# The first batch's norm and one weight split move into the heads of the self attention; heads issue fewer transfers

**Trace summary.** The page is one execution under the profiler, slowest core; times in us unless marked ns, Lnnn a source line. Parts: engine busy times, 40 slices in busy tenths (PEclk is TensorE's granted clock), DMA queues, the critical chain, the costliest instruction groups (busy, mean ns, idle before and its releaser), DMA issues. The chain is left out here.

```text
span 2970.8 us, 53510 instructions
## 1 busy us (share of the span) xinstructions
PE 2721.8 (92%) x20496; PEld 1998.9 (67%) x20496; DVE 1830.0 (62%) x3098; ACT 1305.4 (44%) x2497; POOL 1521.2 (51%) x1420
## 2 busy tenths in 40 slices
PE   7999699999983899969999999999986989799999
PEld 6888577777762677745665666666545767678777
DVE  5443477777755756437777777777738887453453
ACT  1122266666653334316666666666642333122222
POOL 0000388888874444308888888888873443000000
PEclk9999799999995999979999999999987989899999
DMA  6553444444437898622323222232314330412210
GB/s 240 215 214 143 116 131 127 123 130 131 128 84 184 205 218 233 209 95 72 87 73 86 74 80 80 73 87 73 85 48 130 100 96 36 156 36 100 100 36 36
DMA packets 215197, 346.98 MB, mean 117 GB/s; under 512 B 37760, under 2 KB 122368, under 8 KB 214944
## 3 DMA queue, kind: packets, MB, share of 16 engines
q1 hardware_dynamic: 214944, 343.56, 39.2%
HBM read 215.48 MB, written 126.89 MB: 115 GB/s over the span
## 5 line engine op out<-in xcount | busy, mean ns | idle before, releaser
L788 DVE TENSOR_REDUCE cross_shift<-cross_mx 128x1 f32<-128x1024 f32 x512 | 590.2, 1210 | 129.3 <-PE cross_mx L578 129.3
L718 ACT ACTIVATE cross_weights<-cross_et 128x512 f32<-128x512 f32 x1024 | 536.9, 600 | 215.9 <-PE cross_et L604 209.2
L757 POOL TENSOR_TENSOR cross_chain<-cross_chain,cross_weights 128x1024 f32<-128x1024 f32 x192 | 456.5, 2409 | 0.0
L784 DVE CUSTOM_DVE_ANT_0 self_mx<-self_mx,self_tri 128x128 f32<-128x128 f32 (+7 forms) x512 | 372.2, 781 | 62.8 <-PE self_mx L578 55.8
L578 PE MATMUL cross_mx<-cross_k_stack,cross_q_stack 97*128 97x512 f32 x1024 | 366.5, 440 | 21.4 <-DMA cross_k_stack<-len_mask 19.4
L757 POOL TENSOR_TENSOR cross_chain<-cross_weights 128x1024 f32<-128x1024 f32 x128 | 312.4, 2441 | 134.8 <-ACT cross_weights L718 134.8
L718 ACT ACTIVATE self_weights<-self_et 128x512 f32<-128x512 f32 x576 | 296.2, 607 | 176.6 <-PE self_et L604 176.3
L604 PE MATMUL cross_et<-cross_q_stack,cross_k_stack 99*128 99x512 f32 x1024 | 332.4, 405 | 0.9 <-ACT cross_weights L718 0.6
L747 POOL TENSOR_TENSOR self_pair<-self_weights 128x896 f32<-128x896 f32 (+3 forms) x256 | 329.2, 1307 | 0.0
L578 PEld LDWEIGHTS cross_mx<-cross_k_stack,cross_q_stack 97*128 97x128 f32 x1024 | 167.0, 193 | 130.3 <-DVE cross_shift L788 67.3
L621 PE MATMUL cross_acc<-cross_weights,cross_v 128*32 128x256 f32 x4096 | 250.7, 386 | 0.0
(11 more groups left out here) (242 smaller groups left out, 4847.1 us busy)
## 6 DMA issues: line engine op xcount, KB each, us to landing
self_k_stack<-k_split SPq DMA_DIRECT2D x192, 128.0 KB
self_q_stack<-q_split SPq DMA_DIRECT2D x192, 128.0 KB
cross_k_stack<-k_split SPq DMA_DIRECT2D x192, 128.0 KB
cross_q_stack<-q_split SPq DMA_DIRECT2D x192, 128.0 KB
proj_raw<-in_xt SPq DMA_DIRECT2D x16, 1024.0 KB, 8.3
v_heads<-proj_v_batch SPq DMA_DIRECT2D x8, 2048.0 KB, 8.7
q_split<-proj_stage0hi SPq DMA_DIRECT2D x16, 512.0 KB, 3.6
q_split<-proj_stage0lo SPq DMA_DIRECT2D x16, 512.0 KB, 5.2
```

The costliest lines, as they stand in the source:

```text
L718: act.activation(pt[n % 2][buffer][:, at:at + width], scored(n, k)[:, 0:width], ACT.Exp, scale=SCALE)\
L757: pool.tensor_tensor(chain[n % 2][c][:, :], so_far[:, :], pt[n % 2][i][:, :], ALU.add).then_inc(sum_done, 1)
L784: dve.tensor_tensor_reduce(out=scores(n, j, 0, end), in0=scores(n, j, 0, end), in1=tri_sb[:, S - end:S], scale=-1.0, scalar=3e38, op0=ALU.add,
L788: dve.tensor_reduce(out, scores(n, j, 0, S), AX.X, ALU.max, negate=True).then_inc(mx_read, 1)
```

**Old kernel.**

| what | us |
|---|---|
| median of 3 runs (lowest, highest) | 2981.85 (2979.92, 2982.62) |
| the profiled execution's own time | 2972.53 |
| its span | 2970.8 |
| PE busy | 2721.8 (92%) |
| DVE, ACT, POOL busy | 1830.0, 1305.4, 1521.2 |
| PE busy in 900 to 1000, clock 0.67 | 54.88 of 100 |
| PE busy in 1000 to 1100, clock 0.98 | 93.64 of 100 |

**Reference program.**

```
x, ctx: (4, 1024, 512) f32; 16 heads of 32; L0 = decoder layer, L1 = attention on the context
def _mha(x, kv, Wq, Wk, Wv, mask, causal):
    m = mask[:, None]
    Q = einsum('bsd,hdk->bhsk', x, Wq) * m;  K, V from kv in the same way
    energy = einsum('bhsk,bhtk->bhst', Q, K)
    lengths = sum(energy[:, :, 0, :] != 0, axis=-1)
    energy = where(cols >= lengths, -inf, energy)          # and the causal mask
    return einsum('bhst,bhtk->bhsk', softmax(energy / sqrt(dk)), V) * m   # heads side by side
mask0 = 1.0 - all(x == 0, axis=2)
x1 = _layernorm(x + _mha(x, x, Wq1, Wk1, Wv1, mask0, causal=True), ln1_g, ln1_b)
mask1 = 1.0 - all(x1 == 0, axis=2)
x2 = _layernorm(x1 + _mha(x1, context, Wq2, Wk2, Wv2, mask1, causal=False), ln2_g, ln2_b)
z = maximum(x2 @ fc1_w.T + fc1_b, 0.0) * mask0
x3 = _layernorm(x2 + (z @ fc2_w.T + fc2_b) * mask0, ln3_g, ln3_b)
out = x3 + softmax(x3 @ ctx.T) @ ctx
```

**Change tried.**

`attend` gets an optional argument with which the self attention also does the first batch's norm: 8 row tiles, tile c begun at head 20 + 5c and spread over eight heads. For each, PE turns z (head offset 0) and x1 (offset 5) through the three `et` banks, which the two new uses share in turn with the scores. ACT does two sums of absolute values, one scaling and one copy; DVE the multiply by 1/den, the residual, the moments and the low half; POOL the three small operations, gain and shift. Wq of the second projections is loaded at heads 4 to 7 and split at heads 10 to 14. The tensors that hold the first batch's split x1 and split Wq live from before the self attention to the end of `norm_project`, which drops its prologue: its batch 0 starts with products. There the context source of batch 0 and its key mask are loaded at once, and POOL masks both halves before its first step.

In both attention stages each head's q and k stacks are loaded with 4 transfers in place of 6, and z is stored with 1 in place of 4; the bytes are the same.

```diff
-def attend(nc, stage, causal, ident, tri, scr, z_t, den):
+def attend(nc, stage, causal, ident, tri, scr, z_t, den, norm=None):
+    BASE = {20 + 5 * c: c for c in range(NC)} if norm else {}
+        def beside(n, later):
+            return BASE.get(n - later)
+        def bank_order():
+            yield "row", 0
+            for n in range(HEADS):
+                for k in range(NE):
+                    if k == FIRST and n + 1 < HEADS:
+                        yield "row", n + 1
+                    if k == FIRST and norm and n == 18:
+                        yield "den", 0
+                    if k == FIRST and beside(n, 0) is not None:
+                        yield "z", beside(n, 0)
+                    if k == FIRST and beside(n, 5) is not None:
+                        yield "x1", beside(n, 5)
+                    yield n, k
@@ sync, load and store
-                for r, part in enumerate((0, 0, 1)):
-                    sp.dma_start(f32(kst[u][r * DK:(r + 1) * DK, :]), k_rows[part][n, :, :]).then_inc(qk_in[u], 16)
-                for r, part in enumerate((0, 1, 0)):
-                    sp.dma_start(f32(qst[u][r * DK:(r + 1) * DK, :]), q_rows[part][n, :, :]).then_inc(qk_in[u], 16)
+                sp.dma_start(f32(kst[u][0:DK, :]), k_rows[n, 0, :, :]).then_inc(qk_in[u], 16)
+                sp.dma_start(f32(kst[u][DK:3 * DK, :]), k_rows[n, :, :, :]).then_inc(qk_in[u], 16)
+                sp.dma_start(f32(qst[u][0:2 * DK, :]), q_rows[n, :, :, :]).then_inc(qk_in[u], 16)
+                sp.dma_start(f32(qst[u][2 * DK:3 * DK, :]), q_rows[n, 0, :, :]).then_inc(qk_in[u], 16)
...
-                for r in range(HPG):
-                    sp.dma_start(rows[r, :, :], acc_sb[n % 2][r * DK:(r + 1) * DK, 0:2 * P]).then_inc(z_out[n % 2], 16)
+                sp.dma_start(rows, acc_sb[n % 2][:, 0:2 * P]).then_inc(z_out[n % 2], 16)
@@ tensor, after turn_max of each head
+                c = beside(n, 0)
+                if c is not None:
+                    pe.wait_ge(z_in, 16 * (c + 1))
+                    bank_free("z", c)
+                    for d in range(ND):
+                        last = pe.transpose(bank_of("z", c)[:, d * P:(d + 1) * P], z[:, d, :], ident[:, :])
+                    last.then_inc(z_turned, 1)
+                c = beside(n, 5)
+                if c is not None:
+                    pe.wait_ge(x1_done, c + 1)
+                    bank_free("x1", c)
+                    for d in range(ND):
+                        last = pe.transpose(bank_of("x1", c)[:, d * P:(d + 1) * P], x[c % 2][:, d * P:(d + 1) * P], ident[:, :])
+                    last.then_inc(x1_turned, 1)
@@ gpsimd
+                if beside(n, 2) is not None:
+                    norm_offset(beside(n, 2))
+                if beside(n, 4) is not None:
+                    norm_gain(beside(n, 4))
                 if causal:
                     for i in TILES[0]:
                         cut(n, i)
                     add_pair(n, 0)
+                    if beside(n, 4) is not None:
+                        norm_shift(beside(n, 4))
@@ norm_project, sync
-            for c in range(2):
-                load_tile(0, c)
...
+            load_tile(1, 0)
+            sp.dma_start(sel_sb[:, :, :], sel).then_inc(consts_in, 16)
+            sp.dma_start(iota_sb[:, :], iota).then_inc(consts_in, 16)
+            load_w(0)
             sp.dma_start(g_sb[:, :], g_row.partition_broadcast(P)).then_inc(norm_in, 16)
             sp.dma_start(b_sb[:, :], b_row.partition_broadcast(P)).then_inc(norm_in, 16)
+            load_keep(0, 0)
+            load_source(0, 0)
             load_tile(1, 1)
             load_keep(0, 1)
+            load_source(0, 1)
+            load_w(1)
@@ norm_project, tensor
             turn_den()
-            pe.wait_ge(rden_done, 1)
-            for c in range(NC):
-                turn_z(0, c)
-                if c >= 4:
-                    turn_x1(0, c - 4)
             for b in range(B):
                 for j in range(STEPS):
                     step(b, j)
```

More of the change, by code:

```diff
@@ L18 @@
 from contextlib import ExitStack
+from dataclasses import dataclass
 import numpy as np
@@ L389, in attend @@
     E_BANKS = 3
-    READY = 3
+    READY = 5 if norm else 3
     EARLY = ((0, 1), (2, 3), (7,)) if causal else ((0,), (1,), (2,), (3,))
@@ L448, in attend @@
         tri_sb = s.sb("tri", [P, S]) if causal else None
+        if norm:
+            w_raw = s.sb("w_raw", [P, ND, D])
+            x = [s.sb(f"x{i}", [P, D]) for i in range(2)]
+            z = s.sb("z", [P, ND, P])
+            abs_out = s.sb("abs", [P, D])
+            g_sb, b_sb = s.sb("gain", [P, D]), s.sb("shift", [P, D])
+            abs_sum = [s.sb(f"abs_sum{i}", [P, 2]) for i in range(2)]
+            stats = [s.sb(f"stats{i}", [P, 6]) for i in range(2)]
+            mv = [s.sb(f"mv{i}", [P, 2]) for i in range(2)]
+            rs = [s.sb(f"rs{i}", [P, 4]) for i in range(2)]
+            neg_half, minus = s.sb("neg_half", [P, 1]), s.sb("minus", [P, 1])
+            den_sb = s.sb("den", [H, S])
+            rden = s.sb("rden", [P, NC, H])
         mx = [s.wide(f"mx{i}") for i in range(2)]
@@ L467, in attend @@
         z_out = [s.sem(f"z_out{i}") for i in range(2)]
+        if norm:
+            w_in, w_hi_done, w_lo_done = s.sem("w_in"), s.sem("w_hi_done"), s.sem("w_lo_done")
+            norm_in, x_in, z_in = s.sem("norm_in"), [s.sem(f"x_in{i}") for i in range(2)], s.sem("z_in")
+            den_in, den_turned, rden_done = s.sem("den_in"), s.sem("den_turned"), s.sem("rden_done")
+            abs_done, keep0_done = s.sem("abs_done"), s.sem("keep0_done")
+            abs1_done, keep1_done = s.sem("abs1_done"), s.sem("keep1_done")
+            z_turned, zn_done, y_done = s.sem("z_turned"), s.sem("zn_done"), s.sem("y_done")
+            stats_done, mv_done, ve_done = s.sem("stats_done"), s.sem("mv_done"), s.sem("ve_done")
+            rstd_done, negated, offset_done = s.sem("rstd_done"), s.sem("negated"), s.sem("offset_done")
+            xn_done, gained, x1_done = s.sem("xn_done"), s.sem("gained"), s.sem("x1_done")
+            x1_turned, x1t_hi, x1t_lo = s.sem("x1_turned"), s.sem("x1t_hi"), s.sem("x1t_lo")
+            x1_out, mask_out = [s.sem(f"x1_out{i}") for i in range(2)], s.sem("mask_out")
+        def beside(n, later):
+            return BASE.get(n - later)
         def mx_order():
@@ L482, in attend @@
         for b, group in enumerate(mx_order()):
-            for x, tile in enumerate(group):
-                place[tile], number[tile], freed[tile] = (b % 2, x * HALF), len(number), last_in[b % 2]
+            for e, tile in enumerate(group):
+                place[tile], number[tile], freed[tile] = (b % 2, e * HALF), len(number), last_in[b % 2]
             last_in[b % 2] = len(number)
@@ L490, in scores, with bank_of @@
             return mx[buffer][:, at + a:at + z]
[L492 to L498, removed]
-        def turned(n):
[L502 to L509, removed]
+        def bank_order():
[11 more added lines that the diff above has]
+                    yield n, k
+        users = list(bank_order())
+        user_number = {user: i for i, user in enumerate(users)}
+        def bank_of(*user):
+            return et[user_number[user] % E_BANKS]
+        def turned(n):
+            return bank_of("row", n)[0:NC, 0:P]
         def weights(n, i, a, z):
@@ L519, in _ @@
         def _(sp):
-            q_rows = [q_split[part, :, :].rearrange("(n k) s -> n k s", k=DK) for part in range(2)]
-            k_rows = [k_split[part, :, :].rearrange("(n k) s -> n k s", k=DK) for part in range(2)]
+            q_rows = q_split.rearrange("t (n k) s -> n t k s", k=DK)
+            k_rows = k_split.rearrange("t (n k) s -> n t k s", k=DK)
             def load(n):
@@ L543, in store, with load_tile, norm_rows @@
                 rows = z_t[n // H, n % H * DK:(n % H + 1) * DK, :].rearrange("d (r x) -> r d x", r=HPG)
-                for r in range(HPG):
-                    sp.dma_start(rows[r, :, :], acc_sb[n % 2][r * DK:(r + 1) * DK, 0:2 * P]).then_inc(z_out[n % 2], 16)
+                sp.dma_start(rows, acc_sb[n % 2][:, 0:2 * P]).then_inc(z_out[n % 2], 16)
                 sp.dma_start(den[n, :].rearrange("(r x) -> r x", r=HPG), acc_sb[n % 2][0:P:DK, 2 * P:]).then_inc(z_out[n % 2], 16)
+            def load_tile(c):
+                if c >= 2:
+                    sp.wait_ge(x1_out[c % 2], 16 * (c // 2))
+                    sp.wait_ge(x1_turned, c - 1)
+                    sp.wait_ge(abs1_done, c - 1)
+                sp.dma_start(x[c % 2][:, :], norm.x_rows[0, c * P:(c + 1) * P, :]).then_inc(x_in[c % 2], 16)
+                wait(sp, y_done, c)
+                sp.dma_start(z[:, :, :], z_t[0, :, row_block(c, True)].rearrange("(g p) s -> p g s", p=P)).then_inc(z_in, 16)
+            def norm_rows(n):
+                if 4 <= n < 8:
+                    sp.dma_start(w_raw[:, n - 4, :], norm.wq[(n - 4) * P:(n - 3) * P, :]).then_inc(w_in, 16)
+                if n == 12:
```

(166 more changed lines are left out.)

178 lines of the change are left out of this document (85 added, 93 removed).

**Effect.** The edit cost 16.5% of the run time.

| | before | after |
|---|---|---|
| median of 4 runs, us | 2980.89 | 3469.86 (3456.41 to 3489.71) |
| span of the profiled execution, us | 2970.8 | 3454.7 |
| mean granted clock | 0.948 | 0.899 |

The ratio is 1.165, with a 95% interval of 1.159 to 1.171: the kernel is 16% slower. The forecast was 2933 us.

The account below looks back on a forecast made before the run. PE was taken to bound the heads, with the other engines' new work in their slack. A gain of 59 us, less 12, plus 2, made 49 us off 2981.85: 2933 us, range 2918 to 2952.

Parts of the forecast that it names:

- Fewer transfers give nothing inside the heads; 2 us for fills and last stores.: Both attentions: PE bounds the heads, so fewer transfers gain only 2 us, from shorter fills and last stores.
- What PE gets more in the heads is 7 us, with 5 us of short stalls: 12 us.: Self attention heads: tile turns 6.3 us, turned denominators about 1, plus 5 for stalls on shared score banks; 12 us lost.
- The 94 us from the turned denominators to the first K product become 35, a gain of 59 us.: Second projections' start: Q products some 28 us, low clock some 4, ACT's wait about 3 remain of 94; gain 59 us.
- The masking of both source halves: Second projections' start: 5.5 us per half on POOL, ahead of its first norm step; ACT then waits about 3 us.
- The strongest way to the other side: Self attention: POOL and DVE work slows each other, 1.7 us in each of 43 heads, 73 us; about 2995 us.

**Why the prediction was wrong.**

The forecast was 2933 us, 49 us faster; measured was 3469.86 us against 2980.89, a ratio of 1.165.

**"Fewer transfers give nothing inside the heads; 2 us for fills and last stores." This step failed, and it is the main cause.** It counted transfers and bytes, and took PE's 199.69 busy us of 200 as a bound that fewer transfers can't touch. But the merged loads of q and k are another kind of transfer: their source has the outer dimension 2 (high and low) over 32 rows. With them and the single store of z, and no norm work in the heads, the kernel took 3507.5 us against 2992.12; PE's waits for the q and k loads were 283.7 us in the self attention and 120.0 us in the cross attention, against 18.5 and 19.4 before. With the six loads of before put back in the changed kernel it took 3040.5 us, ratio 1.017. With as many transfers as in the change, as many bytes and the same targets, but a source of 64 rows in one dimension (so that the low halves were other data), it took 3042.75 us. So the shape of the source costs some 429 of the 489 us by the medians (3469.86 less 3040.5; 440 by the ratios), and merging as such costs and gives nothing. In the self attention the v load behind the merged loads landed after 13.0 us, against 2.4 before and 3.6 with the source in one dimension, while the mean DMA share between 500 and 700 fell from 0.47 to 0.25. For over half of that stretch the share stood at 0.11 to 0.15, which is the work of two of the 16 engines; one such stretch moved 52 GB/s. That is what the rule of the Trainium skill ("DMA: Bandwidth & Descriptors", section "Why a DMA increments its semaphore by 16 and not by 1") gives for an outer dimension of 2, and the traces agree with it. The bound then moved from PE to the loads: a head of the self attention takes 956.5 / 64 = 14.9 us in place of 8.9.

**"What PE gets more in the heads is 7 us, with 5 us of short stalls: 12 us." The first part held, the stalls were mis-sized.** A turned z or x1 tile costs PE 0.60 us. But with the transfers of before and the norm among the heads the self attention was 667.1 us against 567.4, 100 us more. Missing from the sum were the norm's own transfers, above all the eight stores of the key mask, of 512 bytes each in pieces of 4. Put alone into the kernel before, eight such stores cost 72 us (3055.58 against 2983.49 us). With one contiguous row of 4 KB (ones, not the mask computed) in their place, the changed kernel with the transfers of before went from ratio 1.014 to 0.994, some 59 us, and its self attention took from 319.2 to 925.5, 606.3 us, 61 less. That still is 39 us more than before, in place of 12. Of these, 11.6 us are waits for loads (1.3 before) and 8.2 us waits of PE for DVE, which were not there before; the rest was not resolved.

**"The 94 us from the turned denominators to the first K product become 35, a gain of 59 us." Nearly right.** They became 38.2 us. The masking of both source halves took POOL 15.51 us and not the 11 assumed, and ACT waited 12.3 us for POOL's first norm step behind it, as was named. PE itself waited 4.84 and 2.45 us for DVE, whose multiply came behind its own split of the source (5.0 and 4.0 us), so the delay reached PE over DVE and not over ACT. Of the 55.7 us gained, 47.6 are left at the first load of the cross attention, where 59 were entered; where the other 8 went was not resolved.

**The strongest way to the other side was the wrong one.** It was POOL and DVE slowing each other in the heads, 73 us. In the changed kernel POOL was busy 104.99 us of 200 and had time to spare; the heads stood for loads. With the old transfers and without the stores of the mask, all of the norm's work among the heads lengthened the self attention by 39 us and not by 73. The chance of 0.03 for slower and the range of 2918 to 2952 rested on engine time alone, with no price for any transfer.

What the change gives when its transfers are set right is therefore small. With the old loads and stores, and one row of ones in place of the eight stores of the mask, it took 2964.28 us against 2983.49, a ratio of 0.994 (0.992 to 0.996), or 17 to 19 us. By stages its trace gives 48 us at the second projections less 39 in the heads, 9 us; the trace of before is of an execution below its median, and the rest of the difference is not placed.

**What to carry to other kernels.**

Before transfers are merged, look at the outermost dimension of both sides and not only at their number or bytes. Here, with [2, 32, 1024] into 64 partitions, the load behind it landed some 10 us later than with 32 and 32 rows apart; with [64, 1024] it was about 1 us later. A column of single words stored across 128 partitions is a heavy transfer, which cost 9 us each here, and should not stand ahead of loads on a path without slack. PE busy at 99.8% tells that nothing waits for loads now, and nothing on how much later they may come.

**What the runs showed of the hardware.**

- Merged loads of 256 KB with a source of 2 x 32 rows made later landings at a lower mean DMA share (13.0 us, 0.25) than separate loads (2.4 us, 0.47). Behind them the share stood at 0.13 of 16 engines, two at work, at 52 GB/s. A low and level DMA share with late landings points to transfers on few engines.
- 512 bytes in 128 pieces of 4 keep the DMA engines at 0.7 to 1.2 of their time for 8 us and more at 26 to 38 GB/s, and delay the loads behind them.
- A wait costs more than its length: PE stood from 600 to 604 us, and from 604 to 612 the granted clock was 0.50, 1.2 GHz in place of 2.4. With the eight stores of the mask gone, PE's waits for loads fell by 45 us (56.5 to 11.6) and the self attention by 61 (667.1 to 606.3).
